# GpSimd makes du x B in place in the rows' buffers, farther ahead; TensorE sums seven states behind; rank rows load two steps ahead

## The chip, the cores and the metric

One core of one Trainium2 chip. The metric is the device time of one execution in microseconds; the kernel before took 16366.19 us, the median of three runs from 16362.24 to 16373.3. Engines are named as in the profile: PE (TensorE), DVE (VectorE), ACT (ScalarE), POOL (GpSimd), and SP, which here only issues DMAs.

## What is computed

The reference is a chain of four blocks on an image of 4 x 64 x 64 x 96. The first two contain a selective scan, which is all that the change touches. For each image, each of K = 4 directions through the pixels, each channel d and each of N = 16 states n, with l running over the pixels in that direction's order:

```python
delta = softplus(dts + dt_bias)
h[d, n] = exp(delta[d] * A[d, n]) * h[d, n] + delta[d] * u[d] * B[n]   # one step for each pixel l
y[d] += h[d, n] * C[n]                                                  # sum over n
out = y + D * u                                                         # and the four directions are added up
```

The first block (tag l0s) has 4096 pixels, 4 images and 192 channels; the second (l1s) has 64 x 33 pixels, 4 images and 384 channels.

## The kernel before

The whole program is a sequence of stages; `selective_scan` runs twice, once with tag l0s and once with l1s. It puts channels on the 128 partitions (in l0s two images of 64 channels each) and pixels along the free dimension. A *tile* is one set of 128 rows: 6 tiles in l0s, 12 in l1s. A tile has S steps, a *step* is one direction and one part of the pixels: 16 steps of 1024 pixels in l0s, 12 steps of 704 in l1s; so 96 and 144 steps. A step goes through the 16 *states* n. Each engine has its instructions in an order written out by hand, and semaphores count what is made. For one state n:

- PE spreads row n of B over the partitions into `psB`, a single PSUM buffer (spread_b, L597); for three states (`ON_POOL`, 3, 5 and 14) this is left out.
- DVE makes b(n) = du x B from it (times_b, L798), two states ahead of its scan, and runs the scan h(n) = a(n) h + b(n) along the pixels (scan, L810). For the states of `ON_POOL` it is POOL that makes b(n) (times_b, L756) from a row that SP has loaded, spread, into `brow`.
- ACT makes a(n) = exp(delta A) into one of two PSUM buffers (L699), after h(n-2).
- POOL makes the product p(n) = h(n) x C(n) (L768), into one of six buffers; C(n) comes by a DMA into one of four buffers `c_`.
- PE adds p(n) into `psY` by a matmul with the identity (add_state, L607), `LAG` states behind the spreading; the first two states of a step are added together.

Once a step, for the step that follows: PE multiplies the rank rows (step_size, L583) in `psB`, after b(4); ACT takes them out (project, L654) and runs the parts of softplus (L663 to L680); POOL adds the parts (L730, L734), makes delta (`dt`, L740) and `du` = dt x u (L747). DVE adds `psY` of the step before to `yacc` (add_y, L821). At a tile's end SP stores `yacc` in four pieces and ACT then starts the next one with D x u (L710); SP loads the next tile's parameters (L483), which DVE prepares in the last step (L787 to L790).

What sets the order between engines: p(n) uses the buffer of p(n-6), or for n = 0 to 3 that of p(12) to p(15) of the step before, and so waits until PE has added that one. The product is ready after the scan; the scan needs b. SP waits for p(i) before it loads C(i+4), and after it, in the same order, come the rows for `brow`, the rank rows and B rows of the step after next, and the tile's stores and loads.

## Time and profile before

The profiled execution took 16351.68 us, its span is 16349.9 us.

| | l0s | l1s |
|---|---|---|
| stretch of the span, us | 1120 to 6745 | 7900 to 13880 |
| tiles x steps | 6 x 16 | 12 x 12 |
| POOL busy, us | 5142.97 | 5457.46 |
| DVE busy, us | 5046.70 | 5292.06 |
| PE busy, us | 4090.49 | 4457.52 |
| ACT busy, us | 2419.47 | 2733.94 |
| granted TensorE clock | 0.87 | 0.87 |

How to read it: the two stretches are those in which selective_scan runs. Busy time is the time in which the engine had an instruction in execution. The clock is the mean share of 2.4 GHz that TensorE was granted; its two levels are 1.2 and 2.4 GHz, so 0.5 and 1.0. Matmuls overlap one another, so PE's busy time is not its work at peak. The durations in a timeline row run from the start of an instruction to its end; the next instruction of DVE or POOL starts a little before that.

### The profile page before, as it was taken

The page shows a single profiled execution, that of the slowest core. Times are in us where ns is not written, and L with a number is a line of the kernel's source. Part 1 is how long each engine was busy: PE and PEld are TensorE (multiplying, and loading weights), DVE is VectorE, ACT ScalarE, POOL GpSimd, SP SyncE. Part 2 cuts the span into 40 slices and gives each one's busy share as a digit, 9 for nine tenths or more (in the row PEclk, how much of TensorE's full clock was granted, in tenths as well). Part 3 has the DMA queues.
Part 4 walks back from the last instruction along what each step waited for, and adds up shares of the span by engine and source line. Part 5 has one row for each costly group of instructions (what it writes and reads, how often), then busy time and mean ns, then how long its engine had stood idle before and what let it go on. Part 6 is the DMA issues. An engine that isn't in the chain of part 4 may idle for free. (4 is left out here: it accounts for less than half of the span.)

```text
span 16349.9 us, 152835 instructions
## 1 busy us (share of the span) xinstructions
PE 11518.3 (70%) x35656; PEld 5741.5 (35%) x35656; DVE 12122.9 (74%) x11212; ACT 6974.2 (43%) x8797; POOL 10855.7 (66%) x5782
## 2 busy tenths in 40 slices
PE   6547777777777777776677777777777777757566
PEld 3322222222222222243233333333333333546345
DVE  2349989898988999744688888888888888242355
ACT  5544444444444444434444444444444444312244
POOL 0029999999999999400599999999999998003200
PEclk7768888888888888767788888888888888857766
DMA  3347777777777777542455556565555555243411
GB/s 99 98 112 176 179 181 176 184 176 184 175 182 178 175 185 176 150 117 62 135 176 175 174 175 177 177 177 176 174 174 176 176 175 185 74 129 105 97 49 51
DMA packets 1051906, 2482.63 MB, mean 152 GB/s; under 512 B 290401, under 2 KB 388969, under 8 KB 1033649
## 3 DMA queue, kind: packets, MB, share of 16 engines
q1 hardware_dynamic: 1051057, 2473.45, 56.8%
q8 instruction: 272, 4.46, 0.1%
q14 instruction: 577, 4.73, 0.1%
HBM read 2234.19 MB, written 238.73 MB: 151 GB/s over the span
## 5 line engine op out<-in xcount | busy, mean ns | idle before, releaser
L768 POOL TENSOR_TENSOR l1s_p<-l1s_h,l1s_c 128x704 f32<-128x704 f32 x2304 | 3832.6, 1680 | 485.7 <-DVE l1s_h L810 462.3
L768 POOL TENSOR_TENSOR l0s_p<-l0s_h,l0s_c 128x1024 f32<-128x1024 f32 x1536 | 3595.5, 2356 | 466.1 <-DVE l0s_h L810 453.1
L607 PE MATMUL l1s_psY<-l1s_p,l1s_ident 128*128 128x512 f32 (+1 forms) x9216 | 3659.8, 535 | 141.4 <-POOL l1s_p L768 135.0
L607 PE MATMUL l0s_psY<-l0s_p,l0s_ident 128*128 128x512 f32 x6144 | 3310.1, 674 | 106.8 <-POOL l0s_p L768 100.8
L699 ACT ACTIVATE l1s_a<-l1s_dt,l1s_A 128x704 f32<-128x704 f32 x2304 | 1960.0, 851 | 3178.3 <-DVE l1s_h L810 3173.7
L699 ACT ACTIVATE l0s_a<-l0s_dt,l0s_A 128x1024 f32<-128x1024 f32 x1536 | 1716.0, 1117 | 3167.8 <-DVE l0s_h L810 3161.2
L810 DVE TENSOR_TENSOR_SCAN l0s_h<-l0s_a,l0s_h,l0s_b 128x1024 f32<-128x1024 f32 x1152 | 2690.0, 2347 | 244.7 <-POOL l0s_b L756 244.7
L810 DVE TENSOR_TENSOR_SCAN l1s_h<-l1s_a,l1s_h,l1s_b 128x704 f32<-128x704 f32 x1536 | 2561.8, 1679 | 248.6 <-POOL l1s_b L756 248.6
L607 PEld LDWEIGHTS l1s_psY<-l1s_p,l1s_ident 128*128 128x128 f32 x9216 | 1849.6, 220 | 1849.0 <-issue 1447.0
L597 PE MATMUL l1s_psB<-l1s_Bt,l1s_selB 96*128 96x512 bf16 (+1 forms) x3744 | 972.4, 345 | 1310.8 <-DVE l1s_b L798 1052.3
L607 PEld LDWEIGHTS l0s_psY<-l0s_p,l0s_ident 128*128 128x128 f32 x6144 | 1320.2, 217 | 1487.1 <-issue 1099.3
L798 DVE TENSOR_TENSOR l1s_b<-l1s_du,l1s_psB 128x704 f32<-128x704 f32 x1872 | 1628.1, 870 | 257.4 <-PE l1s_psB L597 241.7
L597 PE MATMUL l0s_psB<-l0s_Bt,l0s_selB 96*128 96x512 bf16 x2496 | 863.1, 432 | 1230.3 <-DVE l0s_b L798 977.1
L798 DVE TENSOR_TENSOR l0s_b<-l0s_du,l0s_psB 128x1024 f32<-128x1024 f32 x1248 | 1500.9, 1203 | 230.0 <-PE l0s_psB L597 207.3
L810 DVE TENSOR_TENSOR_SCAN l1s_h<-l1s_a,l1s_b 128x704 f32<-128x704 f32 x768 | 1233.6, 1617 | 153.1 <-POOL l1s_b L756 145.8
L597 PEld LDWEIGHTS l0s_psB<-l0s_Bt,l0s_selB 96*128 96x128 bf16 x2496 | 190.2, 102 | 2343.2 <-DVE l0s_b L798 1706.6
L810 DVE TENSOR_TENSOR_SCAN l0s_h<-l0s_a,l0s_b 128x1024 f32<-128x1024 f32 x384 | 872.8, 2284 | 97.8 <-POOL l0s_b L756 97.2
L2168 POOL TENSOR_TENSOR l2c_t<-l2c_t 128x384 f32<-128x384 f32 x128 | 127.6, 997 | 1203.5 <-DVE l2c_t L2159 1203.5
L597 PEld LDWEIGHTS l1s_psB<-l1s_Bt,l1s_selB 96*128 96x128 bf16 x3744 | 287.2, 103 | 1721.4 <-DVE l1s_b L798 1337.6
L724 POOL MEMSET l1s_minus<- 128x1 f32 x1 | 0.1, 99 | 1165.8 <-POOLq L49 1165.8
L724 POOL MEMSET l0s_minus<- 128x1 f32 x1 | 0.1, 100 | 1105.7 <-POOLq L49 1105.7
L756 POOL TENSOR_TENSOR l1s_b<-l1s_du,l1s_brow 128x704 f32<-128x704 f32 x432 | 724.4, 1677 | 0.0
(308 smaller groups left out, 14256.3 us busy)
## 6 DMA issues: line engine op xcount, KB each, us to landing
l1s_c<-bc SPq DMA_DIRECT2D x2304, 352.0 KB, 3.8
l0s_c<-bc SPq DMA_DIRECT2D x3072, 256.0 KB, 5.2
l1s_brow<-bc SPq DMA_DIRECT2D x432, 352.0 KB, 4.7
l0s_brow<-bc SPq DMA_DIRECT2D x576, 256.0 KB, 5.8
signs<-l0a_sg SPq DMA_DIRECT2D x32, 768.0 KB, 9.7
l0b_S<-signs SPq DMA_DIRECT2D x16, 1536.0 KB, 12.2
a<-l2b_A SPq DMA_DIRECT2D x16, 1536.0 KB, 5.1
l2c_A<-a SPq DMA_DIRECT2D x32, 768.0 KB, 11.2
```

Source lines behind the costliest of these rows:

```text
L597: mm = nc.tensor.matmul(psB[:, x:y], selB[:, n, :], Bt[:, s % 2, x:y], start=True, stop=True)
L607: mm = nc.tensor.matmul(psY[:, x:y], ident[:], p[:, n % PB, x:y], start=(n == 0), stop=(n == N - 1))
L699: nc.scalar.activation(a[i % AB][:, 0:C], dt[:, s % 2, :], ACT.Exp, scale=A[:, s // halves, n:n + 1]).then_inc(a_made, 1)
L724: nc.gpsimd.memset(minus1[:], -1.0).then_inc(minus1_made, 1)
L756: nc.gpsimd.tensor_tensor(b[:, i % BB, :], du[:, s % 2, :], brow[:, m % RB, :], ALU.mult).then_inc(bp_made, 1)
L768: nc.gpsimd.tensor_tensor(p[:, n % PB, :], h[:, n, :], c_[:, i % CB, :], ALU.mult).then_inc(p_made, 1)
L798: nc.vector.tensor_tensor(b[:, i % BB, :], du[:, s % 2, :], psB[:, 0:C], ALU.mult).then_inc(b_made, 1)
L810: nc.vector.tensor_tensor_scan(h[:, n, :], a[i % AB][:, 0:C], b[:, i % BB, :], 0.0 if s % halves == 0 else h[:, n, C - 1:C], ALU.mult, ALU ...
L2168: nc.gpsimd.tensor_tensor(t3[:], t1[:], t2[:], ALU.add).then_inc(t3_made, 1)
```

## The change

All of it is in selective_scan.

- `ON_POOL` becomes 5, 9, 14. POOL multiplies in place: `brow` has one buffer for each of the three states, POOL writes du x row back into it, and the scan reads it there. `MADE_AT` sets when: after p(11) and p(14) of the step before, and after p(2) of the same step. Buffers b of DVE become three, with a table of slots.
- `LAG` goes from 5 to 7.
- The softplus parts move forward: project on ACT after state 4, the others one state earlier, `dt` and `du` on POOL at states 8 and 9.
- add_y moves from state 3 to state 5.
- Rank rows and B rows get semaphores of their own; the rank rows of the step after next are loaded at state 1.
- The store of `yacc` is issued after p(6) to p(9), and its next start is four pieces, after states 12 to 15.

```diff
-    AB, BB, CB, RB, PB = 2, 4, 4, 2, 6
-    LAG = 5
+    AB, BB, CB, PB = 2, 3, 4, 6
+    LAG = 7
-    ON_POOL = (3, 5, 14)
+    ON_POOL = (5, 9, 14)
+    MADE_AT = (11, 14, 18)
-    AHEAD, FORE = 2, 2
-
-    PROJECT, ABS, EXP, RELU, ADD1, SUB1, LN = 5, 6, 6, 6, 7, 7, 8
-    REST, LOG, DT, DU = 7, 8, 9, 10
-    PARAMS, TAKE, BEGIN_Y = 2, 3, 14
+    FORE = 2
+    B_SLOT = {n: r % BB for r, n in enumerate(n for n in range(N) if n not in ON_POOL)}
+    B_SLOT[N - 1] = 1
+
+    PROJECT, TO_X, ABS, EXP, RELU, ADD1, SUB1, LN = 5, 4, 5, 5, 7, 6, 6, 7
+    REST, LOG, DT, DU = 6, 7, 8, 9
+    PARAMS, TAKE, BEGIN_Y = 2, 5, 12
-    STORE_Y, FETCH = 4, 14
+    STORE_Y, FETCH_B, FETCH_R = 6, 14, 1
...
+    def made_at(i):
+
+        s, n = i // N, i % N
+        return [(s + 1 - at // N, x) for x, at in enumerate(MADE_AT) if at % N == n]
...
-                    if n + AHEAD in ON_POOL:
-                        m = on_pool(i + AHEAD)
-                        sp.wait_ge(bp_made, START + t * S * NP + m + 1)
-                        if m + RB < S * NP:
-                            load_brow(g, m + RB)
+                    if n in ON_POOL:
+                        if s + 1 < S:
+                            load_brow(g, s + 1, ON_POOL.index(n))
...
+                    if n == FETCH_R and (s + 2 < S or nxt):
+
+                        sp.wait_ge(dt_mm, START + t * S + s + 1)
+                        if s + 2 < S:
+                            load_rt(g, s + 2)
...
-                    if i == BEGIN_Y:
-
-                        act.wait_ge(y_stored, START + per_tile * t)
-                        act.wait_ge(y_added, START + t * S)
-                        act.wait_ge(u_loaded, START + per_tile * (t + 1))
-                        nc.scalar.activation(yacc[:], u[:], ACT.Copy, scale=dsum[:]).then_inc(y_started, 1)
+                    if BEGIN_Y <= i < BEGIN_Y + PIECES:
+                        m = i - BEGIN_Y
+                        if m == 0:
+
+                            act.wait_ge(y_stored, START + per_tile * t)
+                            act.wait_ge(y_added, START + t * S)
+                            act.wait_ge(u_loaded, START + per_tile * (t + 1))
+                        x = slice(m * L // PIECES, (m + 1) * L // PIECES)
+                        nc.scalar.activation(yacc[:, x], u[:, x], ACT.Copy, scale=dsum[:]).then_inc(y_started, 1)
...
+            def times_b(t, s, x):
+
+                i = t * S + s
+                pool.wait_ge(du_made, START + i + 1)
+                pool.wait_ge(brow_loaded[x], START + per_row * (i + 1))
+                nc.gpsimd.tensor_tensor(brow[:, x, :], du[:, s % 2, :], brow[:, x, :], ALU.mult).then_inc(bp_made, 1)
...
-                    if n + AHEAD in ON_POOL:
-                        times_b(t, i + AHEAD)
...
+                    for made, x in made_at(i):
+                        if made < S:
+                            times_b(t, made, x)
+                        elif not last:
+                            times_b(t + 1, 0, x)
...
-                dve.wait_ge(h_made, START + t * I + i - BB + 1)
-                nc.vector.tensor_tensor(b[:, i % BB, :], du[:, s % 2, :], psB[:, 0:C], ALU.mult).then_inc(b_made, 1)
+                dve.wait_ge(h_made, START + t * I + b_before(i) + 1)
+                nc.vector.tensor_tensor(b[:, B_SLOT[i % N], :], du[:, s % 2, :], psB[:, 0:C], ALU.mult).then_inc(b_made, 1)
```

On POOL, from the product p(9) of a step on, before (l0s_p are the products, l0s_b is du x B for state 14, made just ahead of p(12)):

```order
L768 TENSOR_TENSOR l0s_p<-l0s_h,l0s_c 128x1024
L739 ISA
L740 TENSOR_TENSOR l0s_dt<-l0s_xdt,l0s_e 128x1024
L764 REGISTER_ALU
L768 TENSOR_TENSOR l0s_p<-l0s_h,l0s_c 128x1024
L743 ISA
L747 TENSOR_TENSOR l0s_du<-l0s_dt,l0s_u 128x1024
L764 REGISTER_ALU
L768 TENSOR_TENSOR l0s_p<-l0s_h,l0s_c 128x1024
L754 ISA
L756 TENSOR_TENSOR l0s_b<-l0s_du,l0s_brow 128x1024
```

The same place now, from p(9) on, with du one state earlier:

```order
L789 TENSOR_TENSOR l0s_p<-l0s_h,l0s_c 128x1024
L767 ISA
L771 TENSOR_TENSOR l0s_du<-l0s_dt,l0s_u 128x1024
L785 REGISTER_ALU
L789 TENSOR_TENSOR l0s_p<-l0s_h,l0s_c 128x1024
L785 REGISTER_ALU
L789 TENSOR_TENSOR l0s_p<-l0s_h,l0s_c 128x1024
L778 ISA
L779 TENSOR_TENSOR l0s_brow<-l0s_du,l0s_brow 128x1024
```

The last row was b(14) for the scan three states on; now it is b(5) for the next step, written into `brow`, and du stands two products ahead of it.

On PE, around the step-size matmuls (L583 before), before; each row of l0s_psY adds one state:

```order
L583 MATMUL l0s_psB<-l0s_rt,l0s_wd 128x512 x2
L589 REGISTER_ALU
L592 REGISTER_ALU
L597 MATMUL l0s_psB<-l0s_Bt,l0s_selB 128x512 x2
L605 REGISTER_ALU
L607 MATMUL l0s_psY<-l0s_p,l0s_ident 128x512 x2
L605 REGISTER_ALU
L607 MATMUL l0s_psY<-l0s_p,l0s_ident 128x512 x2
L589 REGISTER_ALU
L597 MATMUL l0s_psB<-l0s_Bt,l0s_selB 128x512 x2
```

And now (L603 is the step size, L618 the spreading, L628 the adding):

```order
L603 MATMUL l0s_psB<-l0s_rt,l0s_wd 128x512 x2
L626 REGISTER_ALU
L628 MATMUL l0s_psY<-l0s_p,l0s_ident 128x512 x2
L609 REGISTER_ALU
L612 REGISTER_ALU
L618 MATMUL l0s_psB<-l0s_Bt,l0s_selB 128x512 x2
L626 REGISTER_ALU
L628 MATMUL l0s_psY<-l0s_p,l0s_ident 128x512 x2
L609 REGISTER_ALU
L618 MATMUL l0s_psB<-l0s_Bt,l0s_selB 128x512 x2
```

The first sum behind the step size is now state 14 of the step before and stands ahead of spread(6), the second is state 15; the two first states of the new step, which stood between spread(6) and spread(7), have moved behind spread(8).

On ACT, in the first step of a tile, the start of `yacc` was one instruction of 4096 columns behind the exponential of state 14; now:

```order
L720 ACTIVATE l0s_a<-l0s_dt,l0s_A 128x1024 x5
L734 ACTIVATE l0s_yacc<-l0s_u,l0s_dsum 128x1024
L720 ACTIVATE l0s_a<-l0s_dt,l0s_A 128x1024
L734 ACTIVATE l0s_yacc<-l0s_u,l0s_dsum 128x1024
L720 ACTIVATE l0s_a<-l0s_dt,l0s_A 128x1024
```

The first piece stands between the exponentials of states 12 and 13 and carries the wait for the stores.

## Rows read from the trace of the kernel before

**Rows 1.** Two stretches: us; busy PE, PEld, DVE, ACT, POOL; clock, DMA, GB/s.

```profile
1120.00:6745.00 5625.00, 4090.49 (x8828) 1520.84 (x8828) 5046.70 (x2900) 2419.47 (x2220) 5142.97 (x2208) 0.87 0.75 179
7900.00:13880.00 5980.00, 4457.52 (x13543) 2224.83 (x13544) 5292.06 (x4369) 2733.94 (x3349) 5457.46 (x3312) 0.87 0.59 175
```

**Rows 2.** Groups by line: products p; busy and mean ns, idle time before them, releasers.

```profile
L768 POOL TENSOR_TENSOR l0s_p<-l0s_h,l0s_c 128x1024 f32<-128x1024 f32 x1536 | 3595.5, 2356 | 466.1 <-DVE l0s_h L810 453.1 <-PE l0s_psY L607 10.4 <-DMA l0s_c<-bc 2.2
...
L768 POOL TENSOR_TENSOR l1s_p<-l1s_h,l1s_c 128x704 f32<-128x704 f32 x2304 | 3832.6, 1680 | 485.7 <-DVE l1s_h L810 462.3 <-issue 14.4 <-PE l1s_psY L607 6.4
```

**Rows 3.** Waits of DVE for POOL's b: total us, times, longest us.

```profile
DVE l1s_h L810 <- POOL l1s_b L756: 394.4, 146, 3.2
...
DVE l0s_h L810 <- POOL l0s_b L756: 341.9, 99, 4.1
```

**Rows 4.** Timeline of DVE, one step: start, us, instruction, [idle before <- releaser].

```profile
4016.79 1.22 DVE L798 TENSOR_TENSOR l0s_b<-l0s_du,l0s_psB 128x1024 f32<-128x1024 f32 x1 [2.75 <-PE l0s_psB L597]
...
4020.19 1.20 DVE L798 TENSOR_TENSOR l0s_b<-l0s_du,l0s_psB 128x1024 f32<-128x1024 f32 x1
...
4021.30 2.35 DVE L810 TENSOR_TENSOR_SCAN l0s_h<-l0s_a,l0s_h,l0s_b 128x1024 f32<-128x1024 f32 x1
...
4047.07 2.35 DVE L810 TENSOR_TENSOR_SCAN l0s_h<-l0s_a,l0s_h,l0s_b 128x1024 f32<-128x1024 f32 x1 [3.21 <-POOL l0s_b L756]
```

**Rows 5.** Timeline of POOL, the same step, and four products of the second stretch.

```profile
4023.73 2.36 POOL L768 TENSOR_TENSOR l0s_p<-l0s_h,l0s_c 128x1024 f32<-128x1024 f32 x1 [1.01 <-DVE l0s_h L810]
...
4044.52 2.33 POOL L756 TENSOR_TENSOR l0s_b<-l0s_du,l0s_brow 128x1024 f32<-128x1024 f32 x1
4046.82 9.25 POOL L768 TENSOR_TENSOR l0s_p<-l0s_h,l0s_c 128x1024 f32<-128x1024 f32 x4
...
10512.48 6.56 POOL L768 TENSOR_TENSOR l1s_p<-l1s_h,l1s_c 128x704 f32<-128x704 f32 x4
```

**Rows 6.** Timeline of PE, a step of the first stretch, then of the second.

```profile
4063.89 1.87 PE L583 MATMUL l0s_psB<-l0s_rt,l0s_wd 12*128 12x512 bf16 x2 [2.25 <-DMA l0s_Bt<-b]
4067.49 1.03 PE L597 MATMUL l0s_psB<-l0s_Bt,l0s_selB 96*128 96x512 bf16 x2 [1.73 <-ACT l0s_xdt L654]
4068.32 6.02 PE L607 MATMUL l0s_psY<-l0s_p,l0s_ident 128*128 128x512 f32 x8
...
4082.83 0.61 PE L597 MATMUL l0s_psB<-l0s_Bt,l0s_selB 96*128 96x512 bf16 x2 [1.05 <-DVE l0s_b L798]
...
4093.39 3.60 PE L607 MATMUL l0s_psY<-l0s_p,l0s_ident 128*128 128x512 f32 x8
...
10503.97 2.56 PE L607 MATMUL l1s_psY<-l1s_p,l1s_ident 128*128 128x512 f32 x8
...
10515.82 2.61 PE L607 MATMUL l1s_psY<-l1s_p,l1s_ident 128*128 128x512 f32 x4
...
10523.88 1.45 PE L583 MATMUL l1s_psB<-l1s_rt,l1s_wd 12*128 12x512 f32 x4
```

**Rows 7.** Groups by line: DVE's b, du, the add to y, the start of y.

```profile
L798 DVE TENSOR_TENSOR l1s_b<-l1s_du,l1s_psB 128x704 f32<-128x704 f32 x1872 | 1628.1, 870 | 257.4 <-PE l1s_psB L597 241.7 <-POOL l1s_du L747 14.9
...
L747 POOL TENSOR_TENSOR l1s_du<-l1s_dt,l1s_u 128x704 f32<-128x704 f32 x144 | 267.9, 1861 | 0.1
...
L747 POOL TENSOR_TENSOR l0s_du<-l0s_dt,l0s_u 128x1024 f32<-128x1024 f32 x96 | 250.7, 2612 | 0.1
...
L821 DVE TENSOR_TENSOR l0s_yacc<-l0s_psY,l0s_yacc 128x1024 f32<-128x1024 f32 x96 | 172.0, 1792 | 4.8 <-PE l0s_psY L607 4.8
...
L710 ACT ACTIVATE l0s_yacc<-l0s_u,l0s_dsum 128x4096 f32<-128x4096 f32 x6 | 22.2, 3696 | 0.0
```

**Rows 8.** Timeline of SP's DMA issues at a tile's end, one store of y.

```profile
5836.76 1.23 SPq L495 DMA_DIRECT2D y<-l0s_yacc  x2
```

**Rows 9.** DMA issues by line: the stores of y, KB each, median us to landing.

```profile
y<-l1s_yacc SPq DMA_DIRECT2D x96, 132.0 KB, 4.5
...
y<-l0s_yacc SPq DMA_DIRECT2D x48, 256.0 KB, 5.9
```

More of the change, by code:

```diff
@@ L372, in p_before, with b_before @@
         return i - PB if n >= PB else i - N + (N // PB) * PB - (0 if n < N % PB else PB)
-    def on_pool(i):
-        return i // N * NP + sum(m < i % N for m in ON_POOL)
+    def b_before(i):
+        n = i % N
+        same = [m for m in B_SLOT if B_SLOT[m] == B_SLOT[n]]
+        return i - n + max((m for m in same if m < n), default=max(same) - N)
+    def made_at(i):
+        s, n = i // N, i % N
+        return [(s + 1 - at // N, x) for x, at in enumerate(MADE_AT) if at % N == n]
     def chunk(t, k, c):
@@ L415, in selective_scan @@
         b = sb("b", [128, BB, C])
[L416 removed]
+        brow = sb("brow", [128, NP, C])
         h = sb("h", [128, N, C])
@@ L425, in selective_scan @@
         u_loaded = sem("u_loaded")
-        step_loaded = [sem("step_loaded0"), sem("step_loaded1")]
+        rt_loaded = [sem("rt_loaded0"), sem("rt_loaded1")]
+        Bt_loaded = [sem("Bt_loaded0"), sem("Bt_loaded1")]
         c_loaded = [sem(f"c_loaded{i}") for i in range(CB)]
-        brow_loaded = [sem(f"brow_loaded{i}") for i in range(RB)]
+        brow_loaded = [sem(f"brow_loaded{i}") for i in range(NP)]
         params_made = sem("params_made")
@@ L476, in load_step, with load_Bt @@
                     sp.dma_start(rt[:, s % 2, :].rearrange("r (j p) -> r j p", j=r_rows),
-                                 r_in[g, k].rearrange("r (j p) -> r j p", j=r_rows)[:, :, c * RP:(c + 1) * RP]).then_inc(step_loaded[s % 2], 16)
+                                 r_in[g, k].rearrange("r (j p) -> r j p", j=r_rows)[:, :, c * RP:(c + 1) * RP]).then_inc(rt_loaded[s % 2], 16)
                 else:
-                    sp.dma_start(rt[:, s % 2, :], r_in[g, k, :, x]).then_inc(step_loaded[s % 2], 16)
-                sp.dma_start(Bt[:, s % 2, :], b_in[g, k, :, x]).then_inc(step_loaded[s % 2], 16)
+                    sp.dma_start(rt[:, s % 2, :], r_in[g, k, :, x]).then_inc(rt_loaded[s % 2], 16)
+            def load_Bt(g, s):
+                k, c = s // halves, s % halves
+                sp.dma_start(Bt[:, s % 2, :], b_in[g, k, :, c * C:(c + 1) * C]).then_inc(Bt_loaded[s % 2], 16)
             def load_params(j):
@@ L546, in tile @@
                         sp.wait_ge(du_made, START + t * S + S)
-                        sp.wait_ge(y_started, START + t + 1)
+                        sp.wait_ge(y_started, START + PIECES * (t + 1))
                         load_u(*nxt, n // 2)
             load_params(0)
-            load_step(0, 0)
+            load_rt(0, 0)
+            load_Bt(0, 0)
             for m in range(PIECES):
                 load_u(0, 0, m)
+            for x in range(NP):
+                load_brow(0, 0, x)
             for i in range(CB):
                 load_c(0, i)
-            for m in range(RB):
-                load_brow(0, m)
-            load_step(0, 1)
+            load_rt(0, 1)
+            load_Bt(0, 1)
             before = None
@@ L594, in spread_b @@
                     pe.wait_ge(x_made, START + t * S + 1)
-                    pe.wait_ge(step_loaded[0], START + per_load * (t * (S // 2) + 1))
+                if n == 0:
+                    pe.wait_ge(Bt_loaded[s % 2], START + 16 * (t * (S // 2) + s // 2 + 1))
                 for x, y in BANKS:
@@ L770, in tile @@
                         step_sizes(*nxt, n)
+                    for made, x in made_at(i):
[3 more added lines that the diff above has]
+                            times_b(t + 1, 0, x)
             for n in (REST, LOG, DT, DU):
                 step_sizes(0, 0, n)
+            for x in range(NP):
+                if MADE_AT[x] < N:
+                    times_b(0, 0, x)
             with pool.Fori(0, T - 1) as t:
@@ L802, in scan @@
                 if n in ON_POOL:
-                    dve.wait_ge(bp_made, START + t * S * NP + on_pool(i) + 1)
+                    x = ON_POOL.index(n)
+                    operand = brow[:, x, :]
+                    dve.wait_ge(bp_made, START + (t * S + s) * NP + x + 1)
                 else:
+                    operand = b[:, B_SLOT[n], :]
                     dve.wait_ge(b_made, START + t * S * ND + on_dve(i) + 1)
```

44 lines of the change are left out of this document (18 added, 26 removed).

## The prediction

> **What bounds the kernel now.** I first read the busy time of each engine over the two stretches in which selective_scan runs [rows 1]: 5625 and 5980 us, together 71% of the span. No engine is full: POOL is busy 5143.0 and 5457.5 us, DVE 5046.7 and 5292.1 us. Per step (96 in the first stretch, 144 in the second) POOL works 53.6 and 37.9 us, DVE 52.6 and 36.8 us. Then the groups by line: POOL stands 466.1 and 485.7 us in front of its products p, nearly all of it until a scan of DVE has ended [rows 2], so a step lasts about (5143 + 466)/96 = 58.4 us and (5457 + 486)/144 = 41.3 us. Then the waits of DVE: it stands 341.9 and 394.4 us until POOL has made a b [rows 3]. Two engines with nearly the same work stop each other in turn, and the reader should see both halves of that.
>
> One step in the timelines shows how. DVE is held twice: 3.21 us before scan(14), by POOL, and 2.75 us before b(7), by PE [rows 4]. POOL is level with DVE at p(7), for whose scan it waited 1.01 us. From there to the end of b(14) it has ten operations in a row (p, e, p, e, p, dt, p, du, p, b), 4023.73 to 4046.85, which is 2.31 us each [rows 5]; DVE gets through the same states faster, arrives at scan(14) early and must wait, since b(14) was begun only two states ahead. After that POOL has a run of pure products (9.25 us for four), catches up, and waits for DVE, which now stands before b(7). That second wait is PE's: behind spread(6) it sums two states with TensorE at the lower level, 6.02 us for 8 matmuls, where the same 8 take 3.60 us at the upper one [rows 6].
>
> **The change part by part.** Amounts of arithmetic do not change: 16 p, 3 b, 3 softplus parts and 1 du a step on POOL, 16 scans, 13 b and 1 add on DVE. What changes is how far each engine may lag.
>
> Pitches that I use: POOL operation 2.31 us, in the second stretch 6.56/4 = 1.64 [rows 5]; du 2.61 and 1.86 [rows 7]; DVE b 1.11 from start to start [rows 4], in the second 0.78 (0.87 less the same 0.09 of overlap) [rows 7]; add_y 1.70 (1.79 less overlap) [rows 7] and 1.1 by its columns; scans what is left of DVE's step, (52.6 - 13 x 1.11 - 1.70)/16 = 2.28, and (36.8 - 10.1 - 1.1)/16 = 1.60.
>
> (1) POOL's b into the rows' own buffers, ordered 10 to 12 states ahead. POOL then holds DVE up through du alone: du(s+1) comes after p(9), and DVE needs it at b(0), after scan(14). From the start of p(3) to the end of du POOL has 10 x 2.31 + 2.61 = 25.7 us (18.3). From the end of scan(3) to b(0) DVE has 11 scans, 8 b and one add: 25.1 + 8.9 + 1.7 = 35.7 us (24.9). So p(3) may start up to 10.0 us (6.6) behind its scan before DVE waits.
>
> (2) PE seven states behind. PE now sums state 14 right behind the step-size matmuls and state 15 behind spread(6); p(2) reuses the buffer of state 14. Count from the end of b(4): step size 1.87 us (1.45), one state 1.80 (1.28) [rows 6], so p(2) may start at about 3.8 (2.9), p(3) two POOL operations later, at 8.4 (6.2), while scan(3) ended at 2.3 (1.6). POOL must therefore lag at least 6.1 us (4.6) there. That lies below the limit of (1), by 3.9 us and 2.0 us: both hold at once, POOL need not wait, and with 1.0 us (1.1) more work per step than DVE it becomes the bound.
>
> (3) Does DVE keep up? b(6) needs step size, the projection on ScalarE (moved ahead of the exponential of state 5), the sum of state 14 and spread(6): 0.1 + 1.87 + 1.80 + 0.6 = 4.4 us after b(4), when DVE arrives after two scans, 4.5 us. In the second stretch, spread taken by its columns (704 of 1024, 0.42), 0.1 + 1.45 + 1.28 + 0.42 = 3.3 against 3.1. b(10) comes after the sums of 0, 1 and 2, which follow add_y: 3 x 1.80 + 0.6 = 6.0 against 7.9 us (4.3 against 5.6). So at the upper level DVE loses 0 to 0.2 us a step. b(1) now waits for scan(15) just before it, at most the lost overlap and a signal, 0.2 us. Both fit into the 1.0 and 1.1 us. At the lower level a state takes 3.0 us (2.61) and a spread 1.03 (0.71): waits of 1.5 us (1.8) at b(6) and 2.1 (2.9) at b(10) [rows 6]. I take the upper level, as the rows nearest in rhythm have it: spread after a gap of 1.05 us takes 0.61 us, and PE's gap of 1.73 us behind the step size [rows 6] is now filled by the sum of state 14.
>
> (4) Rank rows two steps ahead, and a buffer for each of POOL's three rows. The step size no longer waits for its load; that was not on POOL's path, so nothing is added. SP's load of c for p(i+4) follows p(i); with the b moved, every four products in a row have at least one other POOL operation between them, so it gets no less time than before, when POOL lost 2.2 us to it [rows 2]. I take 0; the other end is one late load of half a microsecond a step, 120 us.
>
> What POOL can win is its waits for scans, sums and rows: 453.1 + 10.4 + 2.2 in the first stretch, 462.3 + 6.4 in the second, 934 us [rows 2]. The 14.4 us of "issue" there stay.
>
> (5) What it costs at the tiles' ends, 5 and 11 of them (6 and 12 tiles). The store of y has moved from products 4 to 7 to products 6 to 9, and the start of the next y on ScalarE from state 14 to state 12. The last store is issued after p(9), behind four loads, six issues in all at about 0.6 us [rows 8], and lands 5.9 us later (4.5) [rows 9]: about 9.0 us after p(9) (6.1 with one issue a load). p(9) ends ten operations after p(3) began, 23.1 us (16.4), so with a lag x the store is done at x + 32.1 (x + 22.5) after scan(3). ScalarE stands in its order from the exponential of state 12, which is ready at 23.2; so the exponential of 13, after a quarter of the 3.70 us copy [rows 7], and with it scan(13) come at x + 34.3 (x + 24), where DVE would be there at 30 (21). DVE loses x + 4 us (x + 3), and POOL, whose lag this eats up, has to build the least lag of (2) again. Following p(13) to p(3): POOL waits 1.7, 1.1, 3.4, 1.1 and 2.3 us, 9.6 us in all; in the second 6.5 us. The parameters of the next tile are loaded after p(14) and needed after scan(2) of the last step; no row times their landing; at 3 us, between nothing and the 5.9 of y, DVE is held by enough to cost POOL 2.8 us (2.7), and between 0 and 6. Sum: 5 x 12.4 + 11 x 9.2 = 163 us, bounds 0 (the lag is never large enough to matter) and 16 x 16 = 256. The first lag of each stage costs 6.1 + 4.6 = 11 us.
>
> The sum, against the profiled execution (16351.7 us, 14.5 under the median of 16366.2): 16351.7 - 934 + 163 + 11 = 15591; plus 14.5 is 15606 us. Own range of this case 15480 to 15720.
>
> **The rivals.** A is the above: POOL the bound, 0.63.
>
> B: PE is late in part of the steps. If the step-size stretch still drops TensorE to the lower level, DVE loses 3.6 us (4.7) a step and becomes the bound at 56.2 us (41.5) against 58.4 (41.3): -211 + 29, about 16190 us if in every step, 15900 in half of them. For it: the spread after the projection takes 1.03 us now [rows 6]. Against it: that gap is filled now, and the 3.21 us stop of DVE, which also empties PE, goes. 0.17 at 15900.
>
> C: the tiles' ends cost nothing, because the lag stays small or stores land sooner: 15606 - 174 = 15432. 0.12.
>
> D, slower: TensorE at the lower level through the whole step. Then 16 sums at 3.0, 13 spreads at 1.03 and the step size fill 63.3 us a step, and 16 x 2.61 + 13 x 0.71 + 1.45 = 52.4 in the second [rows 6]; PE would be the bound, at +4.9 x 96 + 11.1 x 144, up to 18400 us (the records overlap a little). It decides from where the second stretch spends over (41.3 - 27.4)/(52.4 - 27.4) = 56% of its time at that level, 27.4 being the same sum at the upper one; the granted clock of 0.87 [rows 1] is 26% of the time at 1.2 GHz and the rest at 2.4. 0.04.
> The Trainium skill (TensorE: Matmul & The Clock Gate, "What's actually happening") says that the throttled level is the default and that activity releases it; by that rule fewer stops raise the clock, which speaks for A against B and D, and the rows at 1.05 and 1.73 us of idling agree.
>
> E: the stop only moves, from b(14) to du at b(0), and POOL still waits as long. This needs a least lag above the limit of (1), that is 4 us (2 us) more than I count. 16366 us. 0.04.
>
> **How the numbers follow.** The likeliest is A, 15606 us. The range reaches down to C and up to B at half of the steps, 15430 to 15910; beyond lie half of C, the worse part of B, D and E, about 0.2. About 0.2% is what a measurement here can tell from no change. Faster by more: A, C and nearly all of B, 0.91; same: E, 0.04; slower: D and a worse B, 0.05.
>
> **What would show it.** POOL's idle before p falls from 466 and 486 us to under 90 and 140 us, and POOL is busy above 97% of both stretches; DVE's wait for POOL's b is gone, and about 1 us a step stands at b(0) for du; its wait for PE's spread falls under 0.5 us a step. At 5 and 11 places ScalarE's y copy waits for the store, and DVE stands some 10 us before scan(13). The granted clock rises above 0.9. It is wrong if POOL still waits more than 2 us in each step, if DVE waits more than 1.5 us for PE at b(6) or b(10), or if POOL waits for c.

## The result and the profile after

The changed kernel takes 15679.9 us (median of 4 runs, 15675.3 to 15687.4), the kernel before 16367.2 us (4 runs, 16362.2 to 16373.3): a ratio of 0.958, 95% interval 0.9564 to 0.9597. The forecast was 15606 us with a range from 15430 to 15910. The time lies in the range and in the likeliest case's own range (15480 to 15720), 74 us above the forecast. The profiled run took 15681.9 us, its span is 15680.1 us, its mean granted clock 0.847 (0.820 before).

The two stretches of the kernel after, with the columns of [rows 1]:

```profile
1120.00:6372.00 5252.00, 3922.94 (x8828) 1469.57 (x8828) 5024.66 (x2900) 2406.87 (x2235) 5132.03 (x2208) 0.91 0.78 191
7540.00:13195.00 5655.00, 4205.07 (x13535) 2098.84 (x13534) 5288.30 (x4365) 2711.10 (x3383) 5442.50 (x3312) 0.92 0.64 184
```

The busy times of DVE and POOL are what they were, within 26 us; the stretches are shorter. POOL is now busy for 5132.0 of 5252 us (97.7%) and 5442.5 of 5655 us (96.2%), and TensorE's granted clock has risen from 0.87 to 0.91 and 0.92. Where the time went stands in the groups of the products p, which answer to [rows 2] (busy us, mean ns of one, idle us before them and what ended it):

```profile
L789 POOL TENSOR_TENSOR l1s_p<-l1s_h,l1s_c 128x704 f32<-128x704 f32 x2304 | 3834.4, 1699 | 189.2 <-PE l1s_psY L628 134.2 <-DVE l1s_h L842 55.0
L789 POOL TENSOR_TENSOR l0s_p<-l0s_h,l0s_c 128x1024 f32<-128x1024 f32 x1536 | 3582.2, 2352 | 106.9 <-PE l0s_psY L628 76.2 <-DVE l0s_h L842 30.4
```

POOL stood 951.8 us in front of its products and stands 296.1 us now. These 655.7 us, and the 25.9 us by which POOL's busy time fell, make 682 us, where the two profiled runs are 670 us apart: nothing of size was won or lost elsewhere. What ends the wait has changed too, from scans of DVE to sums of PE (psY), and where it lies: 101.9 of the 106.9 us and 188.4 of the 189.2 us stand in the first two and last two steps of the tiles. The waits of DVE in the two stretches, with the columns of [rows 3]:

```profile
DVE l0s_b L827 <- PE l0s_psB L618: 103.9, 88, 2.1
DVE l0s_A_next L816 <- DMA l0s_wd<-wd_signs: 44.6, 6, 10.6
DVE l0s_h L842 <- ACT l0s_a L720: 41.7, 7, 10.0
DVE l0s_b L827 <- POOL l0s_du L771: 23.6, 8, 17.4
...
DVE l1s_b L827 <- PE l1s_psB L618: 144.0, 204, 3.5
DVE l1s_A_next L816 <- DMA l1s_wd<-in_L1wd: 72.5, 12, 16.4
DVE l1s_h L842 <- ACT l1s_a L720: 54.1, 8, 7.2
DVE l1s_b L827 <- POOL l1s_du L771: 38.0, 39, 13.8
```

The waits for POOL's b, 341.9 and 394.4 us in [rows 3], are gone from the list.

### The profile page after: what moved, and what is told of

The parts are those of the page before. It is cut to its first block and busy times, and to the rows that moved or that the text cites. A ratio compares the mean times of both kernels' runs of the same rounds, so it can differ in the third digit from the quotient of the medians.

```text
span 15680.1 us, 152765 instructions
## 1 busy us (share of the span) xinstructions
PE 11127.6 (71%) x35656; PEld 5583.8 (36%) x35656; DVE 12097.7 (77%) x11212; ACT 6942.0 (44%) x8851; POOL 10832.2 (69%) x5782
## 5 line engine op out<-in xcount | busy, mean ns | idle before, releaser
L789 POOL TENSOR_TENSOR l1s_p<-l1s_h,l1s_c 128x704 f32<-128x704 f32 x2304 | 3834.4, 1699 | 189.2 <-PE l1s_psY L628 134.2
L789 POOL TENSOR_TENSOR l0s_p<-l0s_h,l0s_c 128x1024 f32<-128x1024 f32 x1536 | 3582.2, 2352 | 106.9 <-PE l0s_psY L628 76.2
L628 PE MATMUL l1s_psY<-l1s_p,l1s_ident 128*128 128x512 f32 (+1 forms) x9216 | 3437.5, 508 | 106.3 <-DVE l1s_yacc L853 92.2
L628 PE MATMUL l0s_psY<-l0s_p,l0s_ident 128*128 128x512 f32 x6144 | 3209.6, 657 | 118.4 <-DVE l0s_yacc L853 109.0
L628 PEld LDWEIGHTS l1s_psY<-l1s_p,l1s_ident 128*128 128x128 f32 x9216 | 1735.2, 207 | 1686.7 <-issue 1376.3
L842 DVE TENSOR_TENSOR_SCAN l0s_h<-l0s_a,l0s_h,l0s_b 128x1024 f32<-128x1024 f32 x936 | 2173.9, 2343 | 0.0
L842 DVE TENSOR_TENSOR_SCAN l1s_h<-l1s_a,l1s_h,l1s_b 128x704 f32<-128x704 f32 x1248 | 2064.7, 1674 | 0.0
L628 PEld LDWEIGHTS l0s_psY<-l0s_p,l0s_ident 128*128 128x128 f32 x6144 | 1266.4, 210 | 1549.4 <-issue 1260.4
L827 DVE TENSOR_TENSOR l1s_b<-l1s_du,l1s_psB 128x704 f32<-128x704 f32 x1872 | 1627.3, 869 | 201.0 <-PE l1s_psB L618 144.0
L618 PE MATMUL l1s_psB<-l1s_Bt,l1s_selB 96*128 96x512 bf16 (+1 forms) x3744 | 915.3, 327 | 1177.0 <-DVE l1s_b L827 1145.6
L827 DVE TENSOR_TENSOR l0s_b<-l0s_du,l0s_psB 128x1024 f32<-128x1024 f32 x1248 | 1500.5, 1202 | 137.3 <-PE l0s_psB L618 103.9
L618 PE MATMUL l0s_psB<-l0s_Bt,l0s_selB 96*128 96x512 bf16 x2496 | 801.2, 404 | 1074.2 <-DVE l0s_b L827 1061.5
L842 DVE TENSOR_TENSOR_SCAN l1s_h<-l1s_a,l1s_b 128x704 f32<-128x704 f32 x624 | 995.2, 1613 | 93.3 <-ACT l1s_a L720 54.1
L618 PEld LDWEIGHTS l0s_psB<-l0s_Bt,l0s_selB 96*128 96x128 bf16 x2496 | 192.6, 101 | 2020.2 <-DVE l0s_b L827 1700.3
L618 PEld LDWEIGHTS l1s_psB<-l1s_Bt,l1s_selB 96*128 96x128 bf16 x3744 | 275.4, 100 | 1583.4 <-DVE l1s_b L827 1379.1
L842 DVE TENSOR_TENSOR_SCAN l0s_h<-l0s_a,l0s_b 128x1024 f32<-128x1024 f32 x312 | 705.2, 2277 | 53.2 <-ACT l0s_a L720 41.7
L779 POOL TENSOR_TENSOR l1s_brow<-l1s_du,l1s_brow 128x704 f32<-128x704 f32 x432 | 734.7, 1701 | 0.1
```

What stands on the lines that cost most here:

```text
L618: mm = nc.tensor.matmul(psB[:, x:y], selB[:, n, :], Bt[:, s % 2, x:y], start=True, stop=True)
L628: mm = nc.tensor.matmul(psY[:, x:y], ident[:], p[:, n % PB, x:y], start=(n == 0), stop=(n == N - 1))
L779: nc.gpsimd.tensor_tensor(brow[:, x, :], du[:, s % 2, :], brow[:, x, :], ALU.mult).then_inc(bp_made, 1)
L789: nc.gpsimd.tensor_tensor(p[:, n % PB, :], h[:, n, :], c_[:, i % CB, :], ALU.mult).then_inc(p_made, 1)
L827: nc.vector.tensor_tensor(b[:, B_SLOT[i % N], :], du[:, s % 2, :], psB[:, 0:C], ALU.mult).then_inc(b_made, 1)
L842: nc.vector.tensor_tensor_scan(h[:, n, :], a[i % AB][:, 0:C], operand, 0.0 if s % halves == 0 else h[:, n, C - 1:C], ALU.mult, ALU.add).th ...
```

## The experiments

The names are those of the experiments below. The times of the experiments are medians of 5 runs (4 of rows_late, 11 of rows_alone) beside fresh runs of the kernel before on the same chip (16357.6, 16357.9, 16362.2 and 16359.7 us in the four sets, against 16367.2 in the first row; so 10 us between kernels of different sets say nothing). The last column is the idle time in front of the products p in both stretches, read from the same two groups of each kernel's profile.

| kernel | us | ratio to before, 95% | POOL idle before p, us |
|---|---|---|---|
| before | 16367.2 | | 951.8 |
| after | 15679.9 | 0.958 (0.9564–0.9597) | 296.1 |
| rows_late | 16581.2 | 1.0134 (1.0118–1.0149) | 1203.0 |
| rows_alone | 16348.1 | 0.9994 (0.9985–1.0003) | 959.8 |
| b_late | 17591.3 | 1.0752 (1.0737–1.0767) | 2190.8 |
| lag5 | 15730.4 | 0.9615 (0.9602–0.9628) | 351.6 |
| b_alone | 15986.2 | 0.977 (0.9757–0.9784) | 597.5 |
| late_y | 15542.8 | 0.9501 (0.9488–0.9514) | 157.9 |
| early_params | 15701.3 | 0.9597 (0.9584–0.961) | 314.1 |
| both | 15570.6 | 0.952 (0.9507–0.9533) | 194.5 |
| params_apart | 15598.7 | 0.9532 (0.9519–0.9545) | 212.7 |
| reduce_only | 15548.2 | 0.9501 (0.9488–0.9514) | 171.9 |
| params_reduce | 15452.8 | 0.9448 (0.9435–0.9461) | 57.6 |
| lag6_y | 15620.4 | 0.9545 (0.9532–0.9558) | 228.6 |

For each kernel with the change in it, the distance from the changed kernel in time is its distance in POOL's idle time, within 17 us (rows_late +901 and +907, b_late +1911 and +1895, b_alone +306 and +301, late_y -137 and -138, params_reduce -227 and -239). So what is to be explained in each is this idle time.

### The parts of the change

GpSimd's b made late again:

```diff
-    MADE_AT = (11, 14, 18)
+    MADE_AT = (18, 22, 27)
```

> GpSimd's three b are made after p(2), p(6) and p(11) of their own step, two to three states ahead of their scans, as in the kernel before; the seven states of PE and the early rank rows stay. Prediction's steps (1) and (2) (POOL may lag only as far as its own b lets it, and PE's seven states force a least lag of 6.1 us in the first and 4.6 us in the second stretch): the two collide, DVE waits for POOL's b(14) some 7.7 us (6.1) in each step, a step takes about 60.3 us (42.9), and the time is 16750 us, slower than before. Rival (the place of b costs what it cost before and no more): 16370 us. If b's place did not matter: 15680 us.

17591.3 us: slower than before, as steps (1) and (2) of the prediction together demand, and by more than was expected (1911 us over the changed kernel, where 16750 us would have been 1070). The waits of DVE in this kernel:

```profile
DVE l0s_h L842 <- POOL l0s_brow L779: 933.7, 280, 5.8
...
DVE l1s_h L842 <- POOL l1s_brow L779: 962.3, 408, 4.2
```

That is 9.7 and 6.7 us a step where 7.7 and 6.1 were expected, and 280 of 288 and 408 of 432 scans of a b of POOL wait: not b(14) alone, all three. My price was for one collision a step. PE's seven states and the early rows, without the early b, are a loss of 1230 us.

The rank rows loaded late again:

```diff
-    STORE_Y, FETCH_B, FETCH_R = 6, 14, 1
+    STORE_Y, FETCH_B, FETCH_R = 6, 14, 14
```

> The rank rows of the step after next are loaded after p(14) again, just ahead of the B rows, instead of after p(1); the rest is the changed kernel (15679.9 us). Prediction's step (4) (the load was not on POOL's path, so its place is worth nothing): 15680 us, within 30. Theory (with POOL some 8 us behind DVE, p(14) ends late, the load lands after the states at which the step size is due, PE waits, and with it the sums and the products): POOL waits some 2.5 us in each of 240 steps, 580 us, so 16260 us, and PE's wait for the rank rows is among the largest.

16581.2 us, 901 us more than the changed kernel, where 580 were expected, and more than the kernel before. The theory has the sign and the mechanism, but 4.2 and 3.7 us a step in place of 2.5 (POOL waits 476.5 and 670.9 us for sums of PE, against 76.2 and 134.2). The waits of PE for the rows, and one step's issue (SP) and step size (PE) in this kernel:

```profile
PE l1s_psB L603 <- DMA l1s_rt<-r: 492.1, 121, 31.9
...
PE l0s_psB L603 <- DMA l0s_rt<-r: 428.5, 84, 12.0
```

```profile
4065.79 0.84 SPq L486 DMA_DIRECT2D l0s_rt<-r  x1
```

```profile
4072.34 1.87 PE L603 MATMUL l0s_psB<-l0s_rt,l0s_wd 12*128 12x512 bf16 x2 [6.30 <-DMA l0s_rt<-r]
```

The load is issued when p(14) is done, at 4065.8; PE wanted the rows at 4066.0 and has them 6.3 us later. In the kernel before, the same wait was 2.25 us [rows 6]. So I asked whether the early load alone does anything for the kernel before, with its diff there (shortened; the B rows, which shared a semaphore with the rank rows, get one of their own):

```diff
+                    if n == FETCH_R and (s + 2 < S or nxt):   # FETCH_R = 1
+                        sp.wait_ge(dt_mm, START + t * S + s + 1)
+                        load_rt(g, s + 2)   # or the next tile's
-                            load_step(g, s + 2)
+                            load_Bt(g, s + 2)
```

> The kernel before with one part of the change alone: the rank rows of the step after next are loaded after p(1), with a semaphore of their own, instead of after p(14) with the B rows; GpSimd's b two states ahead and PE's five states stay as before. Prediction's step (4) (the load was not on POOL's path): 16360 us, within 20. Rival (PE's waits of 2.2 us for these rows in some steps held DVE and POOL): up to 75 us in the first stretch go, 16290 us. In both cases the 900 us that the late rows cost in the changed kernel belong to the seven states, not to the rows' place alone.

16348.1 against 16359.7 us, 0.9994 with 1 inside its interval: nothing. The early load is worth nothing by itself and 900 us as a condition of the seven states.

PE five states behind, and GpSimd's part alone (five states and late rows):

```diff
-    LAG = 7
+    LAG = 5
-    PARAMS, TAKE, BEGIN_Y = 2, 5, 12
+    PARAMS, TAKE, BEGIN_Y = 2, 3, 12
```

> PE sums five states behind again (and DVE adds y after state 3 instead of 5); GpSimd's b far ahead and the early rank rows stay. Prediction's step (2) turned round: the least lag of POOL falls to about nothing and the greatest lag is 5.5 us, still feasible, so POOL stays the bound and the time is near the changed kernel's, 15650 us, within 60; DVE's wait for the spread in front of b(7) comes back at 0.8 to 2 us a step inside POOL's slack. Rival (the seven states were needed: the wait of 2.75 us in front of b(7) makes DVE the bound again): 15680 + 96 x 2 + 144 x 1 = about 16000 us.

> Of the three parts only GpSimd's b in place and far ahead: PE sums five states behind and the rank rows are loaded after p(14), both as before. Theory (the late rank rows cost 900 us only because seven states force POOL to lag, p(14) and the load behind it then end late; with a small lag the rows land in time): within 100 us of the kernel with five states and early rows, some 15700 us. Rival (POOL as the bound always runs at its greatest lag, the rows come late as they did with seven states): 16300 to 16600 us.

15730.4 us with early rows: 50 us behind the changed kernel, where the theory had 30 us less than it and allowed 60, so it missed by 20 us beyond that and has the wrong sign for this part; the rival's 16000 is excluded. 15986.2 us with late rows: neither theory; half way between. The waits of DVE for the spread in b_alone, and then in lag5:

```profile
DVE l0s_b L827 <- PE l0s_psB L618: 191.2, 165, 3.0
...
DVE l1s_b L827 <- PE l1s_psB L618: 401.2, 269, 3.0
```

```profile
DVE l0s_b L827 <- PE l0s_psB L618: 142.1, 157, 2.7
...
DVE l1s_b L827 <- PE l1s_psB L618: 208.8, 171, 3.8
```

With five states POOL runs nearly level with DVE and waits for its scans (193.6 and 401.2 us in b_alone) and not for PE's sums, so late rows cost 256 us, mostly in the second stretch, and not 901. Built up from the kernel before, GpSimd's b gives 372 us, the early rows then 256, the two more states of PE 50. The first of these steps holds more than b: the earlier softplus parts, the other states of `ON_POOL` and the pieces of `yacc` are in b_alone too, and no run takes them apart.

### The ends of the tiles

The prediction put 119.5 us (5 x 9.6 + 11 x 6.5) on the store of y, and 44 us on the parameters. The first part alone, removed by starting y where the store has long landed:

```diff
-    PARAMS, TAKE, BEGIN_Y = 2, 5, 12
+    PARAMS, TAKE, BEGIN_Y = 2, 5, 16
```

> ScalarE starts the next y in the second step of a tile (states 0 to 3) instead of states 12 to 15 of the first; everything else is the changed kernel (15679.9 us). Theory (the store of y is late, the y copy waits for it, DVE arrives late at scan(13), and POOL then works off its lag and waits): the waits of POOL that follow are about 10.2 us at each of 5 tile ends of the first stretch and 8.1 us at each of 11 of the second, 140 us, so 15540 us, and ScalarE's wait for the store at the y copy is gone. Rival (POOL would build its least lag anew at a tile's end anyway, so the wait only moves): 15680 us, within 30.

15542.8 us, 137 less: the theory, to 3 us. What went is to be seen in the changed kernel's timelines at one such place, ScalarE, DVE and then POOL (start us, us, instruction, [idle before]):

```profile
4670.12 1.15 ACT L734 ACTIVATE l0s_yacc<-l0s_u,l0s_dsum 128x1024 f32<-128x1024 f32 x1 [13.14 <-DMA y<-l0s_yacc]
```

```profile
4672.47 2.29 DVE L842 TENSOR_TENSOR_SCAN l0s_h<-l0s_a,l0s_b 128x1024 f32<-128x1024 f32 x1 [10.01 <-ACT l0s_a L720]
```

```profile
4674.84 2.36 POOL L789 TENSOR_TENSOR l0s_p<-l0s_h,l0s_c 128x1024 f32<-128x1024 f32 x1 [2.17 <-DVE l0s_h L842]
4678.15 2.36 POOL L789 TENSOR_TENSOR l0s_p<-l0s_h,l0s_c 128x1024 f32<-128x1024 f32 x1 [0.95 <-DVE l0s_h L842]
...
4688.61 2.36 POOL L789 TENSOR_TENSOR l0s_p<-l0s_h,l0s_c 128x1024 f32<-128x1024 f32 x1 [3.48 <-PE l0s_psY L628]
4692.01 2.37 POOL L789 TENSOR_TENSOR l0s_p<-l0s_h,l0s_c 128x1024 f32<-128x1024 f32 x1 [1.04 <-PE l0s_psY L628]
4696.84 2.37 POOL L789 TENSOR_TENSOR l0s_p<-l0s_h,l0s_c 128x1024 f32<-128x1024 f32 x1 [2.46 <-PE l0s_psY L628]
```

ScalarE waits for the store, DVE 10.0 us for the exponential behind it, and POOL, once its lag is used up, five times: 2.17, 0.95, 3.48, 1.04 and 2.46 us, where 1.7, 1.1, 3.4, 1.1 and 2.3 were forecast. In late_y the copy waits 5.0 and 4.4 us for the store in all its places together, where it waited 65.0 and 98.2 us.

Then the parameters, loaded eight states earlier:

```diff
+                    if n == FETCH_P and s + 2 == S and nxt:   # FETCH_P = 6
+                        sp.wait_ge(dt_mm, START + t * S + S)
+                        load_params(nxt[1])
                     if n == FETCH_B and (s + 2 < S or nxt):
-                        if s + 2 == S:
-                            load_params(nxt[1])
```

> The next tile's parameters are loaded after p(6) of the last step but one, behind a wait for that tile's last step-size matmuls, instead of after p(14) of it; the rest is the changed kernel (15679.9 us). Theory (the parameters land some 5.5 us after their issue and DVE, PE and POOL stand for them in the last step): POOL gets back 4.9 us at 5 tile ends and 5.3 us at 11, 83 us, so 15597 us, and the waits of DVE for the parameters (44.6 and 72.5 us) are gone. Rival (the wait of DVE for the parameters is covered by POOL's lag; what POOL loses there comes from the loop's end and the late store): 15680 us, within 20.

> Both edits together: y started in the second step, parameters loaded after p(6) of the last step but one. Theory (the two stalls are apart in time, one in the first step and one in the last, so they add): 140 + 83 = 223 us, 15457 us. Rival (after one stall the other eats a lag that has not been rebuilt, so one of the two comes free): no better than the better of the two alone, 15540 us.

15701.3 and 15570.6 us: no gain, 21 and 28 us more than the same kernels with the load late (the intervals of each pair overlap). The rivals have the outcome, but for a reason that neither text knew. The wait for the transfer is gone from DVE's list (the first tile's remains), and yet DVE stands longer. Its operation on the parameters in early_params, and POOL's timeline beside it:

```profile
4573.06 12.71 DVE L818 TENSOR_SCALAR l0s_A_next<-l0s_parm 128x64 f32<-128x64 f32 x1
```

```profile
4571.85 2.35 POOL L781 TENSOR_TENSOR l0s_brow<-l0s_du,l0s_brow 128x1024 f32<-128x1024 f32 x1
4574.17 9.24 POOL L791 TENSOR_TENSOR l0s_p<-l0s_h,l0s_c 128x1024 f32<-128x1024 f32 x4
4583.38 2.33 POOL L781 TENSOR_TENSOR l0s_brow<-l0s_du,l0s_brow 128x1024 f32<-128x1024 f32 x1
4591.89 7.01 POOL L791 TENSOR_TENSOR l0s_p<-l0s_h,l0s_c 128x1024 f32<-128x1024 f32 x3 [6.17 <-PE l0s_psY L630]
```

A minimum over 64 columns is in progress for 12.71 us and ends at 4585.77, when POOL's last operation of six without a gap ends, at 4585.71. The profile shows no wait for it; that POOL holds something that it needs is, so far, a reading of these rows. In the changed kernel the late landing hid this; the same operation there:

```profile
4571.97 0.90 DVE L816 TENSOR_SCALAR l0s_A_next<-l0s_parm 128x64 f32<-128x64 f32 x1 [7.12 <-DMA l0s_wd<-wd_signs]
```

DVE waits 7.12 us for the transfer, and by then POOL has worked off its lag and stops, so that the operation takes 0.90 us. The sign of it was in the profile of the kernel before, where a copy of four columns took most of a POOL operation (2356 ns in [rows 2]):

```profile
L789 DVE COPY l0s_scale<-l0s_parm 128x4 f32<-128x4 f32 x6 | 11.7, 1957 | 0.0
```

One tile's end of the kernel before, DVE and then POOL, shows how long the hold was there:

```profile
5753.26 0.62 DVE L787 TENSOR_SCALAR l0s_A_next<-l0s_parm 128x64 f32<-128x64 f32 x1
...
5753.86 2.30 DVE L789 COPY l0s_scale<-l0s_parm 128x4 f32<-128x4 f32 x1
```

```profile
5751.47 4.66 POOL L768 TENSOR_TENSOR l0s_p<-l0s_h,l0s_c 128x1024 f32<-128x1024 f32 x2
5756.10 2.33 POOL L756 TENSOR_TENSOR l0s_b<-l0s_du,l0s_brow 128x1024 f32<-128x1024 f32 x1
```

Here the minimum ends at 5753.88, right behind the first of two products that follow each other without a gap, and the copy at 5756.16, right behind the second, while POOL goes on with b. So in this kernel DVE got in between two POOL operations, at all 16 tile ends; in early_params, at all 16, it did so only where POOL's run ended, after 2 to 6 operations.

Which operations wait? My next theory was that the TENSOR_SCALAR does and a scan doesn't, since the scans of 1024 columns run beside POOL at their usual 2.3 us. So the minimum became a scan, and the scale and the bias, which are not in the lines shown, went from DVE to POOL, behind p(12) of the last step but one; y starts late, as in late_y:

```diff
-                nc.vector.tensor_scalar(A_next[:], P("alog")..., 80.0, None, ALU.min)
+                nc.vector.tensor_tensor_scan(A_next[:]..., bound[:], P("alog"), 0.0, ALU.max, ALU.min)
```

> As the kernel with both edits (y started in the second step, parameters loaded after p(6) of the last step but one, 15570.6 us), but DVE's minimum over the 128x64 parameters is written as a scan instead of a TENSOR_SCALAR, and the scale and the bias are made by POOL in its own order after p(12) of the last step but one. Theory (with the parameters landed, DVE's TENSOR_SCALAR of 128x64 stood 9.7 us in the first and 7.3 us in the second stretch until POOL's run of operations had an end, so it held DVE, and PE behind it, and then POOL; a scan of the same size runs beside POOL, as the scans of 128x1024 do): POOL's waits of some 8.5 us at 5 tile ends and 6 at 11 go, 108 us, less a few us for POOL's two small operations: 15465 us, and the operation on A_next takes under 0.5 us. Rival (the stall belongs to the last step whatever makes the parameters, by the wait of PE for wd or for its next load): 15570 us, within 20.

It fell: 15598.7 us, 28 more than both; POOL's two added operations are in that time too. The scan in its place waits as well (params_apart, DVE and then POOL):

```profile
4557.00 11.08 DVE L835 TENSOR_TENSOR_SCAN l0s_A_next<-l0s_bound,l0s_parm 128x64 f32<-128x64 f32 x1
```

```profile
4570.46 4.76 POOL L806 TENSOR_TENSOR l0s_p<-l0s_h,l0s_c 128x1024 f32<-128x1024 f32 x2 [2.53 <-DVE l0s_h L859]
```

POOL's run ended at 4570.46 - 2.53 = 4567.93, the scan at 4568.08. This scan reads two tensors of SBUF; the scans of the recurrence read a from PSUM and only b from SBUF. That leaves operations that read one tensor of SBUF and are neither copy nor TENSOR_SCALAR, and reductions can do this whole job (again with the late start of y, and in params_reduce with the early load):

```diff
-                nc.vector.tensor_scalar(A_next[:], P("alog")..., 80.0, None, ALU.min)
+                nc.vector.tensor_reduce(A_next[:]..., parm[:, 0:2 * K * N].rearrange("p (two m) -> p m two", two=2), X, ALU.min)
-                nc.vector.tensor_copy(scale[:], P("scale"))
+                nc.vector.tensor_reduce(scale[:], P("scale").rearrange("p (k one) -> p k one", one=1), X, ALU.add)
-                nc.vector.tensor_tensor(bias[:], P("bias"), P("bias2"), ALU.add)
+                nc.vector.tensor_reduce(bias[:], ..."p (two k) -> p k two"..., X, ALU.add)
```

(64 columns of 80.0 stand ahead of the parameters in the same buffer, so that a pair of columns holds the value and its bound.)

> As the kernel with both edits (y started in the second step, parameters loaded after p(6) of the last step but one, 15570.6 us), but DVE makes the minimum, the sum, the scale and the bias as TENSOR_REDUCE, each of which reads one tensor of SBUF, where the TENSOR_SCALAR, and the scan of two tensors of SBUF in its place, stood until POOL's run of operations had an end. Theory (these operations of DVE wait for a port that POOL holds while it runs without a gap, and a reduction doesn't use it): the minimum takes under 0.5 us, POOL's waits of about 5.2 us at 16 tile ends of the kernel with the later y (15542.8 us) go, 83 us, and 15460 us are left. Rival (any operation of DVE on parameters just loaded stands, or the last step stalls for another reason): 15570 us, within 20.

> The reductions as in the kernel with all three edits and the later y, but the parameters are loaded where the changed kernel loads them, after p(14) of the last step but one. Theory (two causes in a row: first the landing, then the port; the landing alone holds DVE some 5 us, by which time POOL has worked off its lag and leaves the port free): as the kernel with the later y alone, 15540 us, within 20. Rival (the port alone is the cause, the landing isn't late): 15460 us.

15452.8 and 15548.2 us: both as the theory had them, within 9 us. With the early load and the reductions, POOL's idle time before p falls to 57.6 us, and the groups of the minimum and of p read (params_reduce):

```profile
L822 DVE TENSOR_REDUCE l0s_A_next<-l0s_parm 128x64 f32<-128x128 f32 x6 | 1.7, 282 | 10.5 <-DMA l0s_wd<-wd_signs 10.5
...
L794 POOL TENSOR_TENSOR l1s_p<-l1s_h,l1s_c 128x704 f32<-128x704 f32 x2304 | 3814.1, 1681 | 34.2 <-PE l1s_psY L632 20.2 <-DVE l1s_h L848 12.9 <-issue 1.1
L794 POOL TENSOR_TENSOR l0s_p<-l0s_h,l0s_c 128x1024 f32<-128x1024 f32 x1536 | 3578.9, 2349 | 23.4 <-PE l0s_psY L632 16.2 <-DVE l0s_h L848 6.0 <-issue 0.8
```

Neither edit does anything alone, together they give 90 us over late_y: the landing and POOL's hold on DVE are two stops at one place, and either of them hides the other. params_reduce beats both kernels: 227 us under the changed one, 909 us (0.9448) under the one before.

Last, whether seven states are too many once the ends of the tiles are short:

```diff
-    LAG = 7
+    LAG = 6
-    PARAMS, TAKE, BEGIN_Y = 2, 5, 12
+    PARAMS, TAKE, BEGIN_Y = 2, 4, 16
```

> The kernel with the later y (15542.8 us), PE six states behind instead of seven and y added by DVE after state 4 instead of 5. Theory (prediction's step (2): with seven, p(2) waits for a sum behind the step-size matmuls, a least lag of 6.1 and 4.6 us; with six only p(3) does, and the least lag is about 4 and 3 us, so POOL rebuilds less at each tile end): 15520 us, within 25. Rival (the sum in front of the step size gives back a wait of DVE at b(7), as with five states, which cost 50 us): 15570 us or more.

15620.4 us, 78 more than late_y: the theory has the wrong sign, and the time is the rival's (15570 us or more). POOL's waits for sums shrink as the theory said (45.6 + 87.2 to 1.0 + 15.8 us), but its waits for scans grow from 4.1 + 20.7 to 109.2 + 101.0 us. So a lag is not only a thing to rebuild; it is also the stock of work that POOL lives on while DVE stands. The loss is nearly all in the first stretch, where POOL's idle time before p goes from 49.8 to 111.0 us (108.1 to 117.6 in the second), and there DVE waits longer for the spread, as the rival has it: 153.1 us against 99.5, with 71.7 us before b(8), where late_y has 24.0 before b(10). How much is due to the smaller stock and how much to this wait no run separates; of the 61 us, 24 lie in the last two steps of the tiles, where the parameters are.

## Why the prediction was right, and where not

**What bounds the kernel; parts (1) and (2).** Right. The stop in front of scan(14) is gone, POOL's idle time before p is what every one of the runs gains or loses by, nearly all of what is left of it stands at the tiles' ends, and the collision of the two limits shows when one of them is put back (b_late). The least lag, priced by PE's sums behind the step size, came out at 3.48, 1.04 and 2.46 us in the timeline at a tile's end, where the forecast has 3.4, 1.1 and 2.3.

**Part (3), DVE keeps up.** Right in the outcome, wrong in its term. The waits for the spread are where the prediction looked, 72.9 and 67.6 us at b(6) and 24.4 and 51.8 at b(10), but 103.9/96 = 1.08 and 144.0/144 = 1.0 us a step, where 0 to 0.2 were forecast and under 0.5 named as the test; the longest single waits (2.1 and 3.5 us) are above the 1.5 us that it named as a sign of being wrong. I took the upper clock level; in part of the steps it is the lower one, as in one of two steps of the changed kernel that follow each other (PE's sum of state 14 behind the step size in both, and DVE's b(6) in the first):

```profile
4140.02 3.52 PE L628 MATMUL l0s_psY<-l0s_p,l0s_ident 128*128 128x512 f32 x4
...
4195.85 1.98 PE L628 MATMUL l0s_psY<-l0s_p,l0s_ident 128*128 128x512 f32 x4
```

```profile
4144.17 1.22 DVE L827 TENSOR_TENSOR l0s_b<-l0s_du,l0s_psB 128x1024 f32<-128x1024 f32 x1 [1.50 <-PE l0s_psB L618]
```

The four matmuls take 3.52 us in the first (mean granted clock 0.55 from 4140.02 to 4143.33), where I put 1.80, and 1.98 in the second (clock 1.00), in which b(6) doesn't wait. The 1.50 us are the price that the prediction gave for the lower level at b(6). Over all steps the split is plain: where the granted clock was full in the 5 us before b(6), DVE waits 0.0 us for it in 37 steps of the first stretch and 10.0 us in 102 of the second; the other 59 and 42 steps have 72.9 and 57.6 us. It cost nearly nothing because DVE has 1.0 to 1.1 us a step less work than POOL; that spare time was to be spent waiting for du at b(0), and that wait, without its first tile's 17.4 and 13.8 us, is only 6.2 and 24.2 us. So the sum held, and rival B stayed away by a small margin.

**Part (4), the rank rows.** The cost of nothing holds for what the part says (rows_alone: no difference; no wait of POOL for c), but its reason is too short. "Not on POOL's path" was true of the kernel before and false of the changed one without it, by 901 us. I priced the edit against the old lag and not against the lag that part (2) itself demands; a reader who took part (4) at its word would have left the edit out.

**Part (5), the tiles' ends: the term that was mis-sized.** It came out at 163 us in the forecast. The store of y was forecast at 119.5 us and gave back 137 when it was removed. The parameters were forecast at 44 us, from a landing assumed at 3 us; the early load with the reductions gave back 90. The step that failed is "at 3 us, between nothing and the 5.9 of y". In the changed kernel the later of the two parameter loads is issued at 4566.66 and DVE goes on at 4571.97, 5.3 us behind it:

```profile
4566.66 0.40 SPq L498 DMA_DIRECT2D l0s_wd<-wd_signs  x1
```

Over the tiles DVE waits (44.6 - 10.6)/5 = 6.8 and (72.5 - 16.4)/11 = 5.1 us each for this landing, and behind it there stands a second price, POOL's hold on DVE, of which the prediction has no word.

That the sum came within 74 us is in part luck. POOL's idle time before p should have been 952 - 934 + 163 + 11 = 192 us and is 296.1. Of the 104 us more, 19 are the store's (138 taken away in late_y, 119.5 forecast), 57 the parameters' (100 from late_y to params_reduce, 44 forecast), and 29 are left when both are gone (57.6, where the sum leaves 18 + 11); no run says what they are. Against them stand 26 us by which POOL's busy time fell, which the sum held fixed.

**The tests it named.** POOL's idle before p: 106.9 and 189.2 us, where "under 90 and 140" was written: missed, mostly by the two terms above. POOL above 97% busy: 97.7% in the first stretch, but 96.2% in the second, missed there. The wait for POOL's b gone, ScalarE's y copy waiting at 5 and 11 places (65.0 us in 5, 98.2 us in 11), DVE standing 10 us before scan(13), the clock above 0.9: seen. About 1 us a step for du at b(0), and under 0.5 for the spread: missed, and exchanged for each other.

**The rivals.** C (free tile ends, 15432 us) is what the kernel became when these ends were repaired, 15452.8; not what this change did by itself. D and E are excluded by the clock and by the absence of a wait for du. B is there in its cause, in part of the steps, but at 1.08 and 1.0 us a step and not 3.6 and 4.7, which is within DVE's spare time.
